# Banded attention with 64-row head halves: 64x64 score tiles, masks of the same form, shared PSUM slots

### Which function is being tuned?

```python
mod = (_silu(L0_c) @ L0_wmod).reshape(L0_c.shape[0], 6, 1, -1)
...
h = _layernorm(x, axis=-1) * (1 + ca) + sa
q = heads(x @ Wq + bq); k = heads(x @ Wk + bk); v = heads(x @ Wv + bv)
scores = jnp.einsum('bhsd,bhswd->bhsw', q, k_win) / scale
scores = jnp.where(valid[None, None], scores, -jnp.inf)
out = jnp.einsum('bhsw,bhswd->bhsd', softmax(scores), v_win)
...
x = x + ga * (out @ Wo + bo)
h = _layernorm(x, axis=-1) * (1 + cb) + sb
x = x + gb * (sigmoid(xr @ W_r) * (square(relu(xk @ W_k)) @ W_v))
```

### What was edited?

A head no longer shares padded rows with the other head of its pair: head m of a pair has the 64 rows 64m to 64m + 63 of the operands, eight rows for each of its eight columns (six products of parts, one row that serves the parts of the maximum, one spare). `k_ops[b]` loses its second copy and is cleared with ones instead of zeros, `q_ops[b]` with zeros; every batch has buffers of its own. A score matmul uses 64 rows and 64 columns of the array; the four of a unit (heads m, halves j) use the four quarters and write to bank m, partition half j. Masks are written by four matmuls of that same form ahead of them, for the exponentials too, so POOL cuts nothing out any more. The exponentials of two pairs go into a slot of two banks and are read by one ACT instruction. Three slots are shared in turn by exponentials and maxima; a single bank beside the sums serves all else, except in the opening of batch 0 and the end of batch 3, where banks of the slots are used (`roomy`). LAG is 1.

Moved: normalising for batch 1 and later goes from ACT (for batch 1 from DVE) to POOL, `split_maxima` from DVE to POOL, clearing for batch 0 from POOL to ACT. Batch 1 is prepared between the first units (`opening_at`). Moves into the operands are issued group by group with semaphores of their own (24 of 64 KB a batch), and a group's first unit waits for its own 12 alone. On POOL all clearing for batches 1 to 3 now stands between the moves of batch 0 and the loop over the steps, in which `split_maxima(0, 1)` comes first.

```diff
-    KBUF = 3
+    MAX_ROW = len(PRODUCTS)
-    LAG = 2
+    LAG = 1
...
+        ps = ctx.enter_context(nc.psum_tensor("ps", [P, 4, 2, 512], F32))
+        ps_sum = ps[:, 3, 1, :]
...
+            def place(key, slot, banks):
+                for old in dict.fromkeys(held[slot, n] for n in banks if (slot, n) in held):
+                    pe.wait_ge(*read_out(*old))
...
+            def unit(*key):
+                slot = units[0] % 3
+                units[0] += 1
+                return ps[:, slot, :, :], place(key, slot, (0, 1))
+            def bank(*key, roomy=False):
+                slot, n = divmod(spare[0] % 6, 2) if roomy else (3, 0)
+                spare[0] += roomy
+                return ps[:, slot, n, :], place(key, slot, (n,))
...
+            def masked_in_place(to, m, half, masks):
+                where, kinds = masks
+                wide = to[BLK * half:BLK * (half + 1), m, 0:WIN * BLK].rearrange("p (w s) -> p w s", w=WIN)
+                half_rows = slice(BLK * m, BLK * (m + 1))
+                pe.matmul(wide[:, where, :], identB[half_rows, half_rows], band[half_rows, kinds, :], start=True, stop=False,
+                          skip_group_check=True)
...
+                to, filled = unit("max", q)
+                for j in range(2):
+                    i = 2 * i2 + j
+                    for m in range(2):
+                        masked_in_place(to, m, j, FULL_HIGH if i == 0 else LOW_FULL if i == NB - 1 else edges(i))
+                for j in range(2):
...
+                    for m in range(2):
+                        half_rows = slice(BLK * m, BLK * (m + 1))
+                        e = pe.matmul(to[BLK * j:BLK * (j + 1), m, c0:c1],
+                                      q_ops[b][half_rows, GP * g + pp, BLK * i:BLK * (i + 1)],
+                                      k_ops[b][half_rows, GP * g + pp, BLK * lo:BLK * hi], start=False, stop=True,
+                                      skip_group_check=True)
...
+                to, filled = unit("exp", s, half)
+                for j in range(2):
+                    for m in range(2):
+                        masked_in_place(to, m, j, edges(i))
+                for j in range(2):
+                    for m in range(2):
+                        half_rows = slice(BLK * m, BLK * (m + 1))
+                        e = pe.matmul(to[BLK * j:BLK * (j + 1), m, c0:c1],
+                                      k_ops[b][half_rows, GP * g + 2 * half + j, BLK * i:BLK * (i + 1)],
+                                      q_ops[b][half_rows, GP * g + 2 * half + j, BLK * lo:BLK * hi], start=False, stop=True,
+                                      skip_group_check=True)
...
-            normed(1)
-            gate(0)
-            project(1, 0)
-            project(1, 1)
-            project_v(1)
-            for q in range(UNITS // 2):
+            for q in range(UNITS // 2 + AHEAD):
                 max_scores(q)
...
+                if q == UNITS // 2:
+                    move_maxima(0, 0)
+                for stage in opening_at(q)[0]:
+                    prepare(1, stage)
+                for stage in opening_at(q)[1]:
+                    gate(stage)
...
             for s in range(STEPS + LAG):
+                if s < STEPS:
+                    exp_scores(s, 0)
+                for q in max_units(s, 0):
+                    max_scores(q)
+                if s < STEPS:
+                    exp_scores(s, 1)
                 if s == 0:
                     move_maxima(0, 1)
...
-                act.activation(probs[:, s % RING, pp, c0:c1], bank_of("exp", s, pp)[:, c0:c1], ACT.Exp).then_inc(probs_set)
+                act.activation(probs[:, s % RING, half::2, c0:c1], slot_of("exp", s, half)[:, :, c0:c1], ACT.Exp).then_inc(probs_set)
...
+            act.copy(words(q_ops[0][:, :, :]), zero_col.to_broadcast([P, PAIRS * S // 2])).then_inc(q0_cleared)
+            act.copy(words(k_ops[0][:, :, :]), ones_col.to_broadcast([P, PAIRS * S // 2])).then_inc(k0_cleared)
...
-                e = pool.affine_select(out=t, in_=t, compare_op=ALU.is_ge, fill=0.0, base=0,
...
+            keys(pool, 0, 0, 0, hi_set, 2)
+            keys(pool, 0, 0, 1, mid_set, 2)
+            keys(pool, 0, 0, 2, lo_set, 2)
             clear_vals(0)
...
+            for b in range(1, B):
+                pool.memset(words(q_ops[b][:, :, :]), 0.0).then_inc(q_cleared)
+                pool.memset(words(k_ops[b][:, :, :]), ONES).then_inc(k_cleared)
+                if b == 1:
+                    for q in range(UNITS // 2 + AHEAD):
+                        for stage in opening_at(q)[0]:
+                            prepare(1, stage)
+                        if q == UNITS // 2 - 1:
+                            split_maxima(0, 0)
+                        if q == UNITS // 2:
+                            clear_vals(1)
+            for b in range(2, B):
+                clear_vals(b)
             for s in range(STEPS + LAG):
-                if s < STEPS:
-                    mask_probs(s)
+                if s == 0:
+                    split_maxima(0, 1)
...
+        def moved(queue, to, b, g, r, k, part, arrived):
+            queue.dma_start(to[r:P:D, GP * g:GP * (g + 1), :],
+                            qk_parts_of[b % 2][BLK * g:BLK * (g + 1), k, part, :]).then_inc(arrived, 16)
```

More of the change, by code:

```diff
@@ L1 @@
+import struct
 from contextlib import ExitStack
@@ L204, in normalised_at @@
         def normalised_at(s):
[L206 removed]
+            found = [(n, 0, NT) for n in range(NGROUPS - 1) if s == NB * (n + 1) + 2]
             return found + [(NGROUPS - 1, 0, HALF)] * (s == STEPS)
@@ L353, in exp_scores @@
-                for m in range(2):
-                    e = pe.matmul(ps[BLK * m:BLK * (m + 1), c0:c1], k_ops[b % KBUF][:, m, pair, BLK * i:BLK * (i + 1)],
-                                  q_ops[b][:, pair, BLK * lo:BLK * hi], start=not masked, stop=True,
-                                  skip_group_check=True)
+                to, filled = unit("exp", s, half)
+                for j in range(2):
+                    for m in range(2):
+                        masked_in_place(to, m, j, edges(i))
@@ L950, in prepare, with split_maxima @@
                     low_of(b, stage - 9)
+            def split_maxima(n, h):
+                nm, rest = neg_max[:, n % 2, h, :, :, :], max_rest[:, h, :, :, :]
+                parts = [max_parts[:, h, :, :, part, :] for part in range(PARTS)]
+                if n:
+                    pool.wait_ge(*full("rows", n - 1, h))
+                pool.wait_ge(neg_max_set, UNITS * n + UNITS // 2 * (h + 1))
+                step(pool.tensor_copy(parts[0], nm))
+                pool.wait_ge(pool_steps, steps[0])
+                step(pool.tensor_tensor(rest, nm, parts[0], ALU.subtract))
+                pool.wait_ge(pool_steps, steps[0])
+                step(pool.tensor_copy(parts[1], rest))
+                pool.wait_ge(pool_steps, steps[0])
+                pool.tensor_tensor(parts[2], rest, parts[1], ALU.subtract).then_inc(parts_set)
             def clear_vals(b):
```

592 lines of the change are left out of this document (228 added, 364 removed).

### What did one profiled run look like?

The page is one execution under the profiler, slowest core; times in us unless marked ns, Lnnn a source line. Parts: engine busy times, 40 slices in busy tenths (PEclk is TensorE's granted clock), DMA queues, the critical chain, the costliest instruction groups (busy, mean ns, idle before and its releaser), DMA issues.

```text
span 276.3 us, 5992 instructions
## 1 busy us (share of the span) xinstructions
PE 230.9 (84%) x2224; PEld 113.4 (41%) x2224; DVE 161.0 (58%) x348; ACT 147.1 (53%) x366; POOL 131.4 (48%) x273
## 2 busy tenths in 40 slices
PE   0478109789999999999999999999999999789554
PEld 0335103234334444545444446444445444334343
DVE  4956307675866775475877726657666565230552
ACT  7245500022455567775477867645855655886321
POOL 3689992011243353557347434844452255674210
PEclk9997855555699999999999999999999999999965
DMA  5407976300000000334000023430000010000101
GB/s 162 114 1 107 113 109 104 70 0 5 0 5 1 3 4 0 72 89 72 9 1 4 1 61 59 112 44 3 3 4 2 2 41 2 2 5 0 38 2 38
DMA packets 14204, 10.13 MB, mean 37 GB/s; under 512 B 2906, under 2 KB 13951, under 8 KB 14175
## 3 DMA queue, kind: packets, MB, share of 16 engines
q1 hardware_dynamic: 13758, 9.32, 17.1%
q0 software_dynamic: 288, 0.40, 1.2%
q10 hardware_dynamic: 128, 0.03, 0.1%
HBM read 1.91 MB, written 1.05 MB: 11 GB/s over the span
## 4 chain that ended last, share of the span: by engine, by line
PE 72%; DVE 9%; DMA 5%; ACT 4%; issue 4%; SPq 3%; POOL 2%; ACTq 0%; DVEq 0%; POOLq 0%
PE ps_work L320 18%; PE ps_exp L354 14%; PE ps_sum L373 13%; PE ps_work L315 10%; DMA k_ops<-qk_parts 4%; PE ps_exp L259 3%; ACT probs L564 3%; DVE xn L688 2%; PE ps_exp L423 2%; PE ps_exp L428 2%; PE ps_exp L351 2%; SPq L1096 2%; PE ps_exp L434 2%; PE ps_exp L268 2%; PE ps_exp L347 2%
## 5 line engine op out<-in xcount | busy, mean ns | idle before, releaser
L729 DVE TENSOR_REDUCE neg_max<-ps_work 128x2 f32<-128x512 f32 (+1 forms) x128 | 96.3, 756 | 63.0 <-PE ps_work L320 62.7
L564 ACT ACTIVATE probs<-ps_exp 128x320 f32<-128x320 f32 (+2 forms) x256 | 91.6, 397 | 67.3 <-PE ps_exp L354 63.4
L970 POOL TENSOR_SCALAR_AFFINE_SELECT probs<-probs 64x192 f32<-64x192 f32 x192 | 67.4, 365 | 103.5 <-ACT probs L564 99.0
L354 PE MATMUL ps_exp<-q_ops,k_ops 128*64 128x320 bf16 (+2 forms) x512 | 66.5, 298 | 0.0
L320 PE MATMUL ps_work<-k_ops,q_ops 128*64 128x320 bf16 (+2 forms) x512 | 62.0, 319 | 0.0
L315 PE MATMUL ps_work<-band,identB 128*128 128x128 bf16 x256 | 39.0, 238 | 13.8 <-DMA k_ops<-qk_parts 12.4
L373 PE MATMUL ps_sum<-probs,vals 128*32 128x320 f32 (+2 forms) x512 | 42.4, 404 | 0.0
L354 PEld LDWEIGHTS ps_exp<-q_ops,k_ops 128*64 128x64 bf16 x512 | 24.9, 110 | 31.7 <-issue 24.0
L315 PEld LDWEIGHTS ps_work<-band,identB 128*128 128x128 bf16 x256 | 17.0, 100 | 40.6 <-issue 24.3
L320 PEld LDWEIGHTS ps_work<-k_ops,q_ops 128*64 128x64 bf16 x512 | 19.1, 114 | 15.6 <-issue 4.9
L373 PEld LDWEIGHTS ps_sum<-probs,vals 128*32 128x32 f32 x512 | 10.2, 108 | 13.4 <-issue 6.4
(11 more groups left out here) (111 smaller groups left out, 242.8 us busy)
## 6 DMA issues: line engine op xcount, KB each, us to landing
q_ops<-qk_parts SPq DMA_DIRECT2D x24, 128.0 KB, 4.0
k_ops<-qk_parts SPq DMA_DIRECT2D x42, 64.0 KB
xt<-in_L_attn_x_dram SPq DMA_DIRECT2D x4, 256.0 KB, 3.1
out_dram<-xt SPq DMA_DIRECT2D x3, 256.0 KB, 2.3
q_ops<-max_rows SPq DMA_DIRECT2D x28, 6.0 KB
wmod_sb<-in_L_wmod_dram SPq DMA_DIRECT2D x1, 384.0 KB, 3.7
k_ops<-qk_parts POOLq DMA_DIRECT2D x6, 64.0 KB, 5.7
k_ops<-max_ones SPq DMA_DIRECT2D x6, 48.0 KB
```

Of the source, the lines that this page charges most:

```text
L354: e = pe.matmul(ps[BLK * m:BLK * (m + 1), c0:c1], k_ops[b % KBUF][:, m, pair, BLK * i:BLK * (i + 1)], q_ops[b][:, pair, BLK * lo:BLK * hi] ...
L564: act.activation(probs[:, s % RING, pp, c0:c1], bank_of("exp", s, pp)[:, c0:c1], ACT.Exp).then_inc(probs_set)
L729: dve.tensor_reduce(neg_max[:, n % 2, i2, :, pp], slot_of("max", q)[:, :, BLK * w0:BLK * (w1 + 1)], AX.X, ALU.max, negate=True).then_inc(n ...
L970: e = pool.affine_select(out=t, in_=t, compare_op=ALU.is_ge, fill=0.0, base=0, pattern=[[0, POOL_PAIRS], [sign, BLK]], channel_multiplier= ...
```

### What were the times without the change?

| what | value |
|---|---|
| time, median of 3 runs | 275.78 us (275.68 to 279.6) |
| the profiled execution | 277.54 us, its span 276.3 us |
| mean granted TensorE clock | 0.899 |
| busy: PE, DVE, ACT, POOL | 230.9, 161.0, 147.1, 131.4 us |
| first unit of maxima on PE | 41.24 us |
| step 0 begins on PE | about 57.2 us |
| step 3 begins on PE | 74.37 us |
| last step with units of maxima (54) ends | about 234.4 us |

### What happened to the run time?

Change in run time: -8.5%.

The changed kernel takes 254.23 us (median of 4 runs, 252.61 to 254.53) where the kernel before, run beside it, takes 277.21 (median of 4): a ratio of 0.915, 95% interval 0.906 to 0.924, so 7.6 to 9.4% faster. The forecast was 233: the sign and most of the steps held, but the gain came out at a little over half of the 43 us that were forecast, outside the prediction's own range of 222 to 246 and at the very end of the outer one, 213 to 254. The profiled execution took 254.21 us with a span of 252.9; the sum in the prediction made a span of 234. The question is where 19 us went.

A forecast was written before the change was run, and what follows sets the result against it. PE was taken to bound the kernel, 3.08 us a step in steps 3 to 54. Opening 71, steps 126, steps 55 to 63 15.5 and end 21.5 sum to a 234 us span; forecast 233, own range 222 to 246.

The forecast's parts named there:

- The form of the tiles: Scores and masks on PE: 32 matmuls of one form, four side by side, 0.93 us a step, bounds 0.65 and 1.31.
- halves in turn: Rival, PE's scores and masks: tiles of different rows run in turn, 1.31 us a step for 0.93; 244 us, chance 0.11.
- weights in line: Rival, PE's weight loads: four quarters load one by one, 58 ns a matmul; 267 us, chance 0.05.
- a change of form: On PE, switching between tile forms: some 0.12 us each, eight a step before, two left after, 0.24 us.
- bare step: Step where PE has no prepare or finish stage, moves no maxima, turns no sums; put at 1.65 us.
- the bound of 140: Steps 3 to 54: upper bound in us, with 0.27 us a step for slips between engines; forecast 126.
- The outer range: Whole kernel, 213 to 254 us: takes in forecast, full engines and row halves in turn, with the opening's bounds.
- The opening: Up to step 3: first unit near 25.5 us, PE waits ten in step 0, step 3 near 71, bounds 62 and 76.
- Steps 55 to 63: Steps without maxima: 1.15 us on PE and 1.25 on ACT a bare step, with finish(2) 15.5 us against 19.7.
- The end: After step 63: LAG 1 saves one step's lag, 21.5 us against 22.2.
- the slower rival: Rival, from step 0 on: PE's clock stays low, at 1.2 GHz; 290 us, chance 0.06.
- Full engines: Rival, steps 3 to 54: extras slide into neighbouring steps, 110 us instead of 126; 218 us, chance 0.17.

The follow-up runs named there:

- the kernel with repeated masks in the first maxima unit: Changed kernel with the four masks of each step's first maxima unit issued five times over; one run, 254.27 us.
- The later clearing: Changed kernel with POOL clearing batches 2 and 3 in steps 0, 2, 3 and 4, behind the maxima splitting; 246.75 us, ratio 0.894.
- DVE's normalising: Changed kernel with batch 2's second normalising (four tiles, steps 56 and 57) done by DVE instead of POOL; 250.21 us, ratio 0.902.
- full-array masks: Changed kernel with two 128x128 masks instead of four 64x64 ones in each exponential unit; 262.39 us, ratio 0.952.
- the earlier preparing: Changed kernel with batch 3 prepared from step 16 on instead of step 25; 254.23 us, ratio 0.920.
- both kernels with three changes: Changed kernel with later clearing, DVE normalising batch 2 and batch 3 prepared earlier: 244.05 us; the same with sums halved in bare steps: 241.90 us.

### Why was the prediction half right?

*The form of the tiles: right, and cheaper than priced.* Four 64x64 tiles run side by side, and both rivals on that point fall: a unit takes 0.20 us, where halves in turn would have made it 0.35 and weights in line 0.4. PE's busy time in steps 3 to 54 is 112.4 us; 52 steps of the forecast 2.11 are 110. The price of a change of form, 0.12 us, held; the four units came out at 0.21 + 0.20 + 0.20 + 0.26, 0.87 us a step with the change into the sums, instead of 0.93 and 0.12. The 32 weight loads of a step pass in those 0.87 us beside the matmuls, so they don't stand in line. By the rule of the Trainium skill, TensorE: Matmul & The Clock Gate, section LDWEIGHTS (loading the stationary operand), a load of 64 columns takes 53 ns, by estimate, and 32 in line would take 1.7 us.

*DVE and ACT: right in size.* DVE was put at 2.0 us a step and works 1.82, ACT at 1.9 and works 1.56.

*The step that failed* is the one that made a stage of these sums: "So I took for each step the longest of the three sums: 1.65 for a bare step". A bare step takes 2.13 to 2.20, because the engines work one after the other in it: the circle of the slot, measured as 0.50 + 0.70 + 0.05 + 0.26 + 0.68. The prediction named the tie ("they are tied by three slots") and gave it 0.27 us a step as an upper bound, without following one slot around. Its sign of being wrong here was a bare step of over 2.2 us; these stayed just below it, and above the 1.6 to 1.9 that it expected. Over the 22 bare steps from 3 to 54 (45.3 us, 2.06 on average with the narrow ones) that is 9.0 us of the 13.2. Another 4.3 are steps 31 and 33, put at "up to 4.0" and measured at 6.00 and 6.29: stages of two batches that meet, each waiting for the last one's reader, with the maxima unit and the sums queued behind. That is a wait of the kind that a sum of busy times leaves out; which of the waits must go there stays open. The clock has a part in it: in the kernel with repeated masks in the first maxima unit, where it stays at 1.00, steps 33 and 34 take 8.3 us instead of 9.4. The other 28 steps come out level with the forecast in sum. The stage took 139.2 us, just inside the bound of 140. The outer range's upper end, 254, is not what its terms make (244, and 5 us for an opening that ends at 76 us: 249), so it is luck that the time lies at that end and not clearly beyond it.

The rule that the prediction cited, from the Trainium skill, TensorEngine Tiling (Array Packing), section PSUM Bottleneck, that reading PSUM may become the bound, holds in a form of its own here: not by the readers' throughput (DVE is busy 68% of the stage, where over three quarters were forecast for a bare step) but by the time of a single read in the circle.

*The opening: right.* First unit at 24.25 us (25.5), memsets from 50.57 to 62.25 (48 to 60), a wait of 10.04 us ("ten"), step 3 at 72.4 (71). The later clearing shows that these 10 us were the price of the order on POOL: the wait falls by 8 of them.

*Steps 55 to 63: wrong by 4.4 us.* The forecast took a bare step's length and "price nothing" for what POOL was given. In step 58 POOL's normalising is on the path, and so is ACT's reading behind it; then the clock, which was at 1.00 up to 218 us, is at 0.50 from 220 to 224, so that PE's work there runs at half pace. Before, it stayed at 1.00 there. DVE's normalising took 1.1 us off steps 55 to 62, and a clock that stayed at 1.00 went with 2.7 more; so the steps' own length was near right, and the wait and the clock were left out.

*The end:* 21.4 us for 21.5. *The clock:* up from 72 us on, as forecast, with a mean of 0.99 in steps 3 to 54; the slower rival did not come. *Full engines* (218) did not come, since the circle leaves every engine idle for a part of a bare step.

Not tried: a fourth slot, which by the argument would open the circle (the kernel has no bank left over: three slots of two, the sums, the spare), and another order of the four units.

### What carries over to other kernels?

When several engines share fewer buffers than there are units in a step, follow one buffer around (fill, latency, read, next fill, and whatever its filler does in order before it comes back) and take the longest such circle beside the longest busy sum; here it was 2.19 us against 1.65. A block of work that stands between two fills lengthens a circle wherever it stands in one piece, and costs nothing only beside a read. Test a wait by putting a little work on either side of it: the same 0.22 us lengthened a bare step by all of it on one side and by nothing on the other.

### What did the runs show of the hardware?

Four 64x64 tiles with weights of their own, 448 columns in all for each quadrant, pass in 0.20 us at 2.4 GHz, of which the columns are 0.187. A change between tile forms costs PE 0.10 to 0.12 us, by a maxima unit ahead of the sums (0.26 us for 0.14) and by full-array masks among 64x64 tiles. ACT's instructions overlap when they follow each other: each is 0.44 us long at 320 columns, and four in a row span 1.43. POOL normalises a tile of 128x128 in 0.8 us, DVE in 0.5 (1.99 for four).

The clock fell to 0.50 in or behind some waits of PE of 1.1 to 2.5 us: the 1.93 us that ended at 155.78 (window 157 to 160 us), the 1.70 and 1.02 of step 58 (220 to 224), the 1.12 of the same step with full-array masks (226 to 232), and the 2.49 of the earlier preparing (138 to 142), while waits of 0.5 us in every bare step left it at 1.00. But the same wait did not always do it. In the kernel with repeated masks in the first maxima unit the clock stayed at 1.00 from 153 to 165 us behind this one, ahead of the same matmuls as at 155.78:

```profile
156.69 1.13 PE L445 MATMUL ps<-wv_gated,k_sq 128*128 128x128 f32 x8 [1.91 <-DVE vals L706]
```

The 2.17 us of step 18 were followed by 0.50 in the kernel with the earlier preparing alone, and by 1.00 in both kernels with three changes. So no length of wait tells here whether the clock falls, and what else decides it stays open. Where it falls, a step takes up to 1.3 us more (step 31 with the later clearing), and that can be part of the difference between any two of these kernels.
